# Products and low halves of the normalised expert rows moved from VectorE to GpSimd (POOL), their row factor folded into ScalarE's centring, and a new step order

## The diff under test

In stage r the product of a tile with `normw` and the subtraction that gives the low half run on POOL instead of VectorE. The row factor `rms` that was part of VectorE's three-operand product is multiplied into scale and bias beforehand (`row_scale`, `row_bias`, four columns each), and ScalarE's centring uses those, so centring now waits for the second root. The lists of turns are laid out anew on all five engines. VectorE waits, before the low half of shared piece 14, for the last up product of stage b.

```diff
@@ -302,6 +302,8 @@
         rms = scal(TPB)
         xscale = scal(TPB)
         xbias = scal(TPB)
+        row_scale = scal(TPB)
+        row_bias = scal(TPB)
         maxs = scal(8)
         cmax = scal(2)
         lim = scal(8)
@@ -641,6 +643,18 @@
                     pool.wait_ge(ms_ready, b + 1)
                     pool.tensor_tensor(rms, ms, mhalf4, ALU.pow).then_inc(rms_ready, 1)
                     yield
+                    if b == 0:
+                        pool.wait_ge(wc_in, 48)
+                    for t in range(TPB + 1):
+                        if t < TPB:
+                            pool.wait_ge(r_xn, TPB * b + t + 1)
+                            pool.tensor_tensor(xrD[:, t % 2, :], xrD[:, t % 2, :], normw, ALU.mult).then_inc(d_xr, 1)
+                            yield
+                        if t >= 1:
+                            pool.wait_ge(d_hi, TPB * b + t)
+                            pool.tensor_tensor(rows16[:, t - 1, D:2 * D], xrD[:, (t - 1) % 2, :], rows16[:, t - 1, 0:D],
+                                               ALU.subtract).then_inc(d_lo, 1)
+                            yield
 
             take_turns(TURNS["POOL"], {"a": roots_a(), "b": roots_b(), "c": roots_c(), "r": roots_r()})
 
@@ -895,8 +909,8 @@
                         if t < TPB:
                             if t >= 2:
                                 act.wait_ge(d_lo, TPB * b + t - 1)
-                            act.activation(xrD[:, t % 2, :], xtile(TPB * b + t), ACT.Identity, bias=nb["r"][:, t:t + 1],
-                                           scale=rstd["r"][:, t:t + 1]).then_inc(r_xn, 1)
+                            act.activation(xrD[:, t % 2, :], xtile(TPB * b + t), ACT.Identity, bias=row_bias[:, t:t + 1],
+                                           scale=row_scale[:, t:t + 1]).then_inc(r_xn, 1)
                             yield
                         if t >= 1:
                             act.wait_ge(d_xr, TPB * b + t)
@@ -1687,7 +1701,7 @@
                     yield
                     dve.wait_ge(r_root, b + 1)
                     wait(dve, r_xs, TPB * b)
-                    shift("r").then_inc(r_nb, 1)
+                    shift("r")
                     dve.tensor_tensor(ms, rstd["r"], rstd["r"], ALU.mult)
                     dve.tensor_scalar(xscale, rstd["r"], tg[:, 3:4], 1.0, ALU.mult, ALU.add)
                     dve.drain()
@@ -1696,19 +1710,10 @@
                     dve.drain()
                     dve.tensor_scalar(ms, ms, 1e-6, None, ALU.add).then_inc(ms_ready, 1)
                     yield
-                    dve.wait_ge(wc_in, 48)
                     dve.wait_ge(rms_ready, b + 1)
-                    for t in range(TPB + 1):
-                        if t < TPB:
-                            dve.wait_ge(r_xn, TPB * b + t + 1)
-                            dve.scalar_tensor_tensor(xrD[:, t % 2, :], xrD[:, t % 2, :], rms[:, t:t + 1], normw,
-                                                     ALU.mult, ALU.mult).then_inc(d_xr, 1)
-                            yield
-                        if t >= 1:
-                            dve.wait_ge(d_hi, TPB * b + t)
-                            dve.tensor_tensor(rows16[:, t - 1, D:2 * D], xrD[:, (t - 1) % 2, :], rows16[:, t - 1, 0:D],
-                                              ALU.subtract).then_inc(d_lo, 1)
-                            yield
+                    dve.tensor_tensor(row_scale, rstd["r"], rms, ALU.mult)
+                    dve.tensor_tensor(row_bias, nb["r"], rms, ALU.mult).then_inc(r_nb, 1)
+                    yield
 
             def weights_s():
                 dve.wait_ge(rw_hi, 1)
@@ -1717,6 +1722,8 @@
                 yield
                 for n, (src, c0, cn) in enumerate(SHARED_PIECES):
                     dve.wait_ge(sw_hi, n + 1)
+                    if n == len(GATE_PIECES) - 2:
+                        dve.wait_ge(b_up, HC * BATCH)
                     dve.scalar_tensor_tensor(sw16[src][:, 1, c0:c0 + cn], stage[n % 3][:, 0:cn], WS,
                                              sw16[src][:, 0, c0:c0 + cn], ALU.mult, ALU.subtract).then_inc(sw_lo, 1)
                     yield
```

```diff
 TURNS = {
...
     "PE": (
...
-        "c1 b2 c1 b2 c3 b2 c1 b4 c1 b1 c1 b4 c1 b1 c1 b2 c1 b3 c2 b3 c1 b1 c12"
+        "a1 b1 c2 b3 a1 c1 a1 c1 a5 c1 a2 c5 b1 c1 b2 c1 b3 c2 b4 c3 b2 c1 b4 c1 b2 c1 b3 c1 b1 c1 b9 c8"
...
     "ACT": (
...
-        "r2 b2 c2 b1 r4 c1 r1 c12 s7 r2 s1 r1 s2 r2 s1 r7"
+        "r2 s1 r1 b1 r1 b1 s1 c1 b2 r1 b2 r1 s1 b1 c1 r1 c1 r1 b1 r4 c1 r1 s2 b1 c1 b2 c1 b5 s3 c7 s2 c1 s6 r12"
...
     "DVE": (
...
-        "c1 r1 b1 r1 s1 r1 b1 r2 b1 c2 r2 s2 b1 r1 c2 b1 c9 s2 c1 s1 c1 s1 r3 s2 r1 s1 r2 s1 r1 s2 r2 s1 r3"
+        "s1 b6 c3 s1 c1 s5 c1 s2 c1 s1 c1 s2 c1 r5"
...
     "POOL": (
-        "a3 b1 a3 b1 a1 c1 a2 r2 a1 b1 a1 c1 a1 r2 b1 c1 r2 c1 r2"
+        "a3 b1 a3 c1 b1 a2 r7 a1 r3 c1 b1 a2 r4 a1 r4 c1 r2 b1 r10 c1 r10"
...
     "SP": (
-        "c1 a1 c1 a4 c1 a1 r1 s3 c1 s7 r1 s6 r1 s12 r2"
+        "a1 c2 a3 c1 a1 r1 a1 c1 s3 r1 s13 r1 s12 r2"
```

## The computation

```python
x = x + tanh(g_xattn[0]) * L0_xattn(layernorm(x), fside, ctx)            # stage a: int8 linear layers
x = x + tanh(g_ffn[0])   * L0_ffn(layernorm(x), w_up, w_down)            # stage b: Hadamard, ternary weights
x = x + tanh(g_xattn[1]) * L1_xattn(layernorm(x), ctx, Wq, bq, Wk, bk)   # stage c: attention
x = x + tanh(g_ffn[1])   * L1_ffn(layernorm(x), w_norm, w_router, ...)   # stage r feeds this

def L1_ffn(inp, ...):
    var = mean(inp * inp, axis=-1, keepdims=True)
    x = w_norm * (inp * rsqrt(var + 1e-6))       # the rows of this study
    probs = softmax(x @ w_router)                # top 4 of 32 experts
    ...                                          # each expert: (silu(x@w_gate) * (x@w_up)) @ w_down
    sh = silu(x @ sw_gate) * (x @ sw_up) @ sw_down
    out = out + sigmoid(x @ w_shared_gate) * sh
    return inp + out
```

## Baseline

| | |
|---|---|
| time, median of 3 runs | 1307.3 us (1305.0 to 1308.5) |
| the profiled execution | 1303.0 us, span 1301.2 us |
| mean granted TensorE clock | 0.945 of full speed |
| PE busy | 1133.8 us (87%) |
| VectorE (DVE) busy | 802.0 us (62%) |
| ScalarE (ACT) busy | 582.8 us (45%) |
| GpSimd (POOL) busy | 165.1 us (13%) |

### One profiled run, no edit

The page is one execution under the profiler, slowest core; times in us unless marked ns, Lnnn a source line. Parts: engine busy times, 40 slices in busy tenths (PEclk is TensorE's granted clock), DMA queues, the critical chain, the costliest instruction groups (busy, mean ns, idle before and its releaser), DMA issues.

```text
span 1301.2 us, 16484 instructions
## 1 busy us (share of the span) xinstructions
PE 1133.8 (87%) x6516; PEld 684.0 (53%) x6516; DVE 802.0 (62%) x1411; ACT 582.8 (45%) x871; POOL 165.1 (13%) x163
## 2 busy tenths in 40 slices
PE   3557779988897975997999998999999999999768
PEld 2335445555444442443444444777777777775323
DVE  5577877998877965252221221776777677773665
ACT  3754655766778564320120211555555555551110
POOL 0000000000000000005760000000000000001776
PEclk9579889999998987998999998999999999999989
DMA  8240140161031235923553002899999999974666
GB/s 324 73 162 1 33 146 1 49 227 48 1 126 66 67 99 131 358 92 138 210 204 66 1 1 98 241 301 288 315 320 296 297 273 282 276 217 170 202 211 201
DMA packets 181244, 215.03 MB, mean 165 GB/s; under 512 B 90800, under 2 KB 126256, under 8 KB 180656
## 3 DMA queue, kind: packets, MB, share of 16 engines
q1 hardware_dynamic: 170928, 180.43, 45.9%
q0 software_dynamic: 10240, 33.56, 7.7%
HBM read 125.62 MB, written 67.37 MB: 148 GB/s over the span
## 4 chain that ended last, share of the span: by engine, by line
PE 49%; DMA 5%; DVE 3%; POOL 2%; issue 2%; ACT 1%; DVEq 0%; POOLq 0%
PE banks L1338 20%; PE banks L1299 13%; PE banks L1350 9%; PE banks L1317 7%; DMA rows_mem<-expert_rows,small_u 4%; POOL rows_mem L663 2%; DVE X L1888 1%; PE banks L1280 0%; DVE arena L1851 0%; DVE arena L1822 0%; DVE arena L1825 0%; ACT arena L942 0%; DMA expert_rows<-arena 0%; DMA arena<-in_L_ffn_sw_down_dram 0%; ACT arena L939 0%
## 5 line engine op out<-in xcount | busy, mean ns | idle before, releaser
L1338 PE MATMUL banks<-rows_mem,arena 128*128 128x256 f16 (+1 forms) x2304 | 259.5, 274 | 6.5 <-DVE arena L1851 5.6
L1338 PEld LDWEIGHTS banks<-rows_mem,arena 128*128 128x128 f16 (+1 forms) x2304 | 235.5, 107 | 32.9 <-issue 7.1
L1299 PE MATMUL banks<-rowsT_mem,arena 128*128 128x512 f16 x924 | 205.3, 383 | 14.5 <-DVE arena L1720 14.5
L1299 PEld LDWEIGHTS banks<-rowsT_mem,arena 128*128 128x128 f16 x924 | 91.0, 99 | 126.3 <-DVE arena L1720 15.3
L663 POOL DMA_INDIRECT rows_mem<-expert_rows,small_u x64 | 71.2, 1112 | 546.6 <-DMA expert_rows<-arena 515.9
L1317 PE MATMUL banks<-arena 128*128 128x512 f16 x528 | 119.3, 390 | 23.8 <-DVE arena L1825 14.1
L1350 PE MATMUL banks<-arena 128*128 128x512 f16 (+1 forms) x576 | 129.8, 379 | 0.4 <-DVE arena L1871 0.4
L939 ACT ACTIVATE arena<-banks 128x512 f32<-128x512 f32 x44 | 26.1, 593 | 186.0 <-PE banks L1299 186.0
L1317 PEld LDWEIGHTS banks<-arena 128*128 128x128 f16 x528 | 52.4, 100 | 90.6 <-issue 16.3
L1822 DVE SCALAR_TENSOR_TENSOR arena<-banks,arena 128x512 f32<-128x512 f32 x44 | 30.4, 692 | 104.0 <-ACT arena L939 102.8
L1350 PEld LDWEIGHTS banks<-arena 128*128 128x128 f16 (+1 forms) x576 | 56.1, 98 | 61.9 <-issue 0.8
(11 more groups left out here) (200 smaller groups left out, 1579.2 us busy)
## 6 DMA issues: line engine op xcount, KB each, us to landing
dispatched_rows<-arena SPq DMA_DIRECT2D x4, 4096.0 KB, 15.3
expert_rows<-arena SPq DMA_DIRECT2D x32, 512.0 KB, 5.4
rows_mem<-in_L_ffn_w_gate_dram SPq DMA_DIRECT2D x16, 704.0 KB, 6.1
rows_mem<-in_L_ffn_w_up_dram SPq DMA_DIRECT2D x16, 704.0 KB, 7.5
arena<-in_L_ffn_w_gate_dram SPq DMA_DIRECT2D x16, 704.0 KB, 5.2
arena<-in_L_ffn_w_up_dram SPq DMA_DIRECT2D x16, 704.0 KB, 6.8
shared_pairs<-arena SPq DMA_DIRECT2D x3, 2816.0 KB, 24.0
rows_mem<-in_L_ffn_w_down_dram SPq DMA_DIRECT2D x16, 512.0 KB, 4.5
```

The lines of the kernel that those rows point to most:

```text
L1299: last = pe.matmul(bank[4 + 2 * (c % 2) + w], wt[:, wp, j, c * P:(c + 1) * P], XRT[:, b, xp, j, :], start=(n == 0 and j == 0), stop=(n == ...
L1338: last = pe.matmul(bank[2 + c][0:fn, w * CAP:(w + 1) * CAP], wt[:, wp, j, f0:f0 + fn], erT[s][:, xp, j, :], start=(n == 0 and j == 0), sto ...
```

## Timing with the edit

New time over old: 1.029, so slower.

The kernel after takes 1346.6 us (median of four runs, 1340.9 to 1348.5), the kernel before 1307.9 us (four runs): the ratio is 1.029, 95% interval 1.026 to 1.032. It is 39 us slower. The profiled execution took 1340.9 us, span 1339.1 us.

The account below looks back on a forecast made before the run. In the front part, before the dense expert products, neither PE nor VectorE was taken to bind alone; behind the router, PE. 7 us earlier less 2 us for the last rows gives 5 us: 1302 us, range 1292 to 1312.

Parts of the forecast that it names:

- The new order was taken as a help: Front part: a third of 17 us off VectorE before the last batch, with the new order, brings the last mixing step 7 us earlier.
- VectorE loses 22.8 us: Front part: 32 operations leave VectorE, 16 of 744 ns and 16 of 684 ns; 17 us lie before the last batch.
- POOL needs 1.05 us for an operation: Last batch: twice the 524 ns of a 512-column memset, 8.4 us for eight operations one behind another.
- The last batch's rows cost 2 us more: Last batch: centring waits 2.5 us longer for the second root, eight operations go through POOL; net about 2 us later.
- The router waited at 535.8 us for the transposed rows of batch 3: Router's end: its last eight matmuls start after a 2.75 us stall, when batch 3's transposed rows return from memory.
- the round trip of 17 us: From the last low half leaving VectorE at 518.5 us to the router's last eight matmuls at 535.8 us.
- The strongest way to the other side: POOL takes 1.8 us an operation, last rows finish 6 us later than estimated, earlier batches block VectorE: 1312 us; slower 0.22.

## Looking back

### Why the prediction was wrong

The prediction said 5 us faster, 1302 us, within 1292 to 1312. The kernel became 39 us slower (1346.6 us against 1307.9).

**The main cause is the new step order, 31.8 us, of which two places cost 26.6.** With the old order and only the work moved to POOL the kernel took 1314.8 us. With the new order but the two places put back it took 1320.0 us. The 5.2 us between these two were not taken apart.

- ScalarE's first step became a cast of router weights whose load lands at about 35 us. ScalarE idled 24.1 us, and the first centring ran at 35.8 us instead of 15.9. Putting this cast back behind the first batch's early steps, alone, gave 1332.8 us, 13.8 us less.
- In the last batch of attention the shift stood behind a weight split on VectorE, and the centring behind three on ScalarE. Their loads wait in the DMA queue behind 12.7 us of transpose issues. The root was ready at 505.8 us, the shift ran at 519.2 us. Putting shift and centring first, alone, gave 1335.5 us, 11.1 us less.

**The second cause is the work on POOL, mainly that its operations block VectorE's.** With the old order it makes the kernel 7 us slower than before (1314.8 against 1307.4), though VectorE has less to do. With the new order and the two places put back, cutting POOL's operations to 4 columns gave 1304.1 us against 1320.0, 16.0 us less. With memsets that take 1.17 us for each operation but read nothing the kernel took 1308.8 us, so 11.3 of the 16.0 us go without the reads; up to the router it is 12.2 of 13.8. The 16.0 is not to be set against the 7: with 4 columns neither engine does the work, so VectorE is relieved in full, and the order is another.

Step by step:

- *The new order was taken as a help: "with the new order" 7 us would reach the last mixing step.* This is the step that failed. The addition of the last mixing step began 39 us later (541.1 against 502.0), not 7 earlier. With the work moved and the old order kept it still began 7.1 us later (509.1), so the relief of VectorE did not reach it either. The diff showed "s1" as ScalarE's first turn, and the timeline before showed the last router load issued only at 25.4 us, while centring ran at 15.9 us: the 20 us could have been read off. Likewise "c3 s1 c1" on VectorE and "s3 c7" on ScalarE put a load's user ahead of the critical step.
- *VectorE loses 22.8 us.* It lost 5.4: with full operations on POOL 12.5 us of VectorE's time were blocking, as the run with 4 columns shows (796.2 us busy against 783.7). Of the other 4.9 us, 1.2 are eight new small products of 0.15 us each. About 2.6 us (an estimate) are overlap: busy time counts a stretch once, and the removed operations shared some 0.08 us each with their neighbours (one began at 516.41 us and lasted 0.75, the next began at 517.08). The last 1 us was not taken apart.
- *POOL needs 1.05 us for an operation, estimated from a memset.* Undisturbed ones took 1.27 us (product) and 1.16 us (low half); over all sixteen of each the means were 1.365 and 1.275 us. The means are 30% and 21% above the estimate.
- *The last batch's rows cost 2 us more.* Right in mechanism, too small in size: the centring began 2.4 us after the shift, where it had begun 0.2 us after it. The chain from the last addition to the store grew from 16.6 to 19.7 us, 3.1 us, and to 22.3 us, 5.7 more, with the work moved in the old order.
- *The router waited at 535.8 us for the transposed rows of batch 3.* A misreading, and with it the round trip of 17 us: only eight matmuls stood behind that stall, and a batch has 48, so its rows had been there for 40 matmuls; the program has no wait before the last eight. What stalled them for 2.75 us no row shows. Stored at 518.6 us, the rows would by the 10.5 us that store and transpose took in the kernel after have landed at about 529 us (an estimate), about when the router began (528.3). In the kernel before, the router hardly had to wait for the rows; in the kernel after it did, and PE idled 15.2 us.
- *The strongest way to the other side: POOL slow and blocking VectorE, 1312 us.* Most of it happened: POOL's operations took up to 1.98 us beside VectorE's, VectorE was blocked in the earlier batches, and with only the work moved the last rows took 5.7 us longer, where the estimate was 2 and this way had 8. That kernel took 1314.8 us, 7 us slower. This way was named, with a chance of 0.22 for all that is slower; the order as a risk was not named at all.

The Trainium skill, SBUF — State Buffer, section "Who interferes with whom", says that a VectorE instruction with two SBUF inputs contends with a GpSimd instruction that reads SBUF but not with one that only writes it, and calls the shared port pair "an exclusive lock". The traces agree: the 128x1024 addition of VectorE took 2.29 us beside POOL's product and 1.21 alone. It began at 443.01 us and ended 1.08 us after the product did (445.30 against 444.22), nearly its whole time alone. Its mean went from 1302 ns to 1212 ns when POOL only wrote.

### What to carry to other kernels

In a statically ordered kernel, check each step that a change moves forward against the landing time of its load in the trace before: one cast ahead of its load holds up everything behind it on that engine and on the engines that follow; here one such cast cost 13.8 us. Moving elementwise work from VectorE to POOL is no relief by the busy time removed, as each operation is longer there and, while it reads SBUF, holds up VectorE's; here 22.8 us moved off VectorE were a loss of 7 us with the old order. When a stall is read as a wait for data, count what had already run on that data.

### What the runs showed of the hardware

- POOL took 1.27 us for a product and 1.16 us for a subtraction of 128x512 where VectorE took 0.744 and 0.684, 1.7 times as long.
- Blocking goes both ways: POOL's product took 1.98 us and 1.63 us beside VectorE's operations (1.27 alone), and its 4-column operations 0.20 us when free and up to 1.29 us beside a 128x1024 operation of VectorE.
- VectorE's float32 multiply of an SBUF tile by a column (128x512, one tensor input) was blocked too: its mean of twelve rose from 487 ns to 711 ns with full POOL operations, and to 535 ns with memsets. So memsets that only write are not quite free: two small operations with a constant (128x2, two of each) also rose, from 169 and 166 ns with 4-column operations to 562 and 494 ns with memsets, while VectorE's operations with two tensor inputs kept their times.
